# A kernel of attention, experts and two layernorms: weight offsets fetched in the last shared chunks, loops of two engines written out, the last squares on ScalarE

### What is the reference?

```python
x = layernorm(x + attention(x, Wq, bq, Wk, bk, Wv, bv, Wo, bo))     # x: 4 x 512 x 256, float32
# the second half, on 2048 tokens of 256:
probs = softmax(x @ w_gate)                       # 8 experts
topk_w, topk_ids = top_k(probs, 2);  topk_w = topk_w / sum(topk_w)
combine = sum(topk_w[..., None] * one_hot(topk_ids, 8), axis=1)
gu = einsum('th,ehf->etf', x, w_gate_up)          # 2 x 128 wide per expert
eo = einsum('eti,eih->eth', silu(g) * u, w_down)
routed = einsum('te,eth->th', combine, eo)
shared = (silu(g_sh) * u_sh) @ w_sh_down          # g_sh, u_sh = split(x @ w_sh_gate_up), 512 wide each
x = layernorm(x + routed + shared)
```

### What was edited?

Five things change.

- PE reads the weight offsets of all 40 tiles (ten reads of four) inside the shared chunks (2,2) to (3,1), instead of four per ring in the expert stage. The shared chunk (3,1) moves ahead of the first transposes.
- The loops of ACT and DVE over the rings are written out; waits and addresses become constants. SyncE reads a tile's row number ahead of its wait.
- DVE's order in the shared chunks of batch 2 changes: the product (2,0) comes before the row table, the low part of the last batch's x1 later.
- The two rows per token are loaded in 16 transfers of one tile instead of 8 of two.
- For batches 0 to 2 of the second norm the mean comes from sums that the last add accumulates, and the variance from squares on ACT; bn_stats stays for batch 3.

```diff
-        def rstd(v, link, h, fused, work=None):
+        def rstd(v, link, h, fused, work=None, squares=None):
...
                 va, t = (work[:, n] for n in range(2))
-            link(v.tensor_scalar(va, mv[:, h, :, 1], EPS_LN, None, ALU.add))
+            if squares is None:
+                link(v.tensor_scalar(va, mv[:, h, :, 1], EPS_LN, None, ALU.add))
+            else:
+                link(v.tensor_scalar(va, squares, 1.0 / D, EPS_LN, ALU.mult, ALU.add))
...
+            def row_of(j):
...
+                return sp.value_load(row_i[0:1, RING - 1 + j:RING + j], min_val=0, max_val=SPARE)
+            sp.wait_ge(S["rows_out"], 1)
+            first = [sp.snap(row_of(j)) for j in range(RING)]
+            sp.wait_ge(S["pads_in"], 16 * NE)
+            sp.wait_ge(S["spare_in"], 16)
...
+            def load_tile(j, u, row):
+                sp.dma_start(xg[:, u, :], x_scat[bass.ds(row, P), :]).then_inc(xg_in[u], 16)
...
             for b in range(NB):
                 sp.wait_ge(S[f"scattered{b}"], 16 * TOPK * TB)
-            sp.wait_ge(S["pads_in"], 16 * NE)
-            sp.wait_ge(S["spare_in"], 16)
-            sp.wait_ge(S["rows_out"], 1)
-            def load_tile(j, u):
-                if j >= RING:
-                    sp.wait_ge(S["dst_out"], 2 * (j - RING + 1))
-                row = sp.value_load(row_i[0:1, RING - 1 + j:RING + j], min_val=0, max_val=SPARE)
-                sp.dma_start(xg[:, u, :], x_scat[bass.ds(row, P), :]).then_inc(xg_in[u], 16)
-            for j in range(NT):
-                load_tile(j, j % RING)
+            for j in range(RING):
+                load_tile(j, j, first[j])
+            for j in range(RING, NT):
+                row = sp.snap(row_of(j))
+                sp.wait_ge(S["dst_out"], 2 * (j - RING + 1))
+                load_tile(j, j % RING, row)
...
                     sp.wait_ge(S["sdn_mm"], 4)
-                rows = slice(2 * n * UNIT * P, 2 * (n + 1) * UNIT * P)
-                sp.dma_start(pair[n].rearrange("p i j d -> p i (j d)"),
-                             y_scat[rows, :].rearrange("(i p j) d -> p i (j d)", p=P, j=TOPK)).then_inc(pair_in[n], 16)
+                for u in range(UNIT):
+                    i = n * UNIT + u
+                    sp.dma_start(pair[n][:, u].rearrange("p j d -> p (j d)"),
+                                 y_scat[2 * i * P:2 * (i + 1) * P, :].rearrange("(p j) d -> p (j d)", p=P, j=TOPK)
+                                 ).then_inc(pair_in[i], 16)
...
-            def shared_gu(b, c, part=None):
...
+            def fetch_weights():
+                if not at:
+                    pe.wait_ge(S["te_out"], 1)
+                tiles = te_i[0:1, RING - 1 + len(at):RING - 1 + len(at) + RING]
+                _, more = nc.values_load_multi_w_load_instructions(
+                    tiles, engines=[mybir.EngineType.PE], min_val=0, max_val=(NE - 1) * EX_W,
+                    skip_runtime_bounds_check_because="tile_rows holds the expert's number at NE - 1")
+                at.extend(more)
+            def shared_gu(b, c, part=None, fetches=0):
...
                                       k == 0, k == KD - 1)
+                        if g * KD + k >= 2 * KD - fetches:
+                            fetch_weights()
...
             shared_gu(2, 1)
-            shared_gu(2, 2)
-            shared_gu(2, 3)
-            shared_gu(3, 0)
+            shared_gu(2, 2, fetches=1)
+            shared_gu(2, 3, fetches=3)
+            shared_gu(3, 0, fetches=3)
...
-            pe.wait_ge(S["te_out"], 1)
             pe.wait_ge(S["wf_split"], 2 * NCH)
-            at = weights_of(0)
+            shared_gu(3, 1, fetches=3)
             e_transposed(0, 0, 1)
             e_transposed(1, 1, 1)
-            shared_gu(3, 1)
-            pe.wait_ge(S["sh_out"], (NB - 1) * CS + 2)
+            pe.wait_ge(S["sh_out"], (NB - 1) * CS + 1)
             e_gate_up(0, 0, at[0])
             e_transposed(2, 2, 1)
             e_gate_up(1, 1, at[1])
+            pe.wait_ge(S["sh_out"], (NB - 1) * CS + 2)
             e_h_transposed(0, 0)
             e_transposed(3, 3, 1)
...
                     s = i * RING + (v + 2)
                     e_transposed(s + 2, v, i + 2)
-                    e_gate_up(s + 1, (v + 3) % RING, at[RING - 1] if v == 0 else coming[v - 1])
-                    if v == 0:
-                        coming = weights_of(i + 1)
+                    e_gate_up(s + 1, (v + 3) % RING, at[s + 1])
                     e_h_transposed(s, (v + 2) % RING)
-                    e_down(s - 1, (v + 1) % RING, at[v + 1] if v < RING - 1 else coming[0])
-                at = coming
+                    e_down(s - 1, (v + 1) % RING, at[s - 1])
...
             act.wait_ge(S["num_mm"], T)
+            shared_hh(3, 0)
             e_x_hi(0, 0)
             e_x_hi(1, 1)
-            shared_hh(3, 0)
...
             e_h_hi(1, 1)
-            e_y(0, 0, None)
-            for s in range(2, 2 + RING - 1):
-                e_x_hi(s + 2, (s + 2) % RING)
-                e_silu(s + 1, (s + 1) % RING)
-                e_h_hi(s, s % RING)
-                e_y(s - 1, s - 1, None)
-            with act.Fori(0, NT // RING - 2) as i:
-                for v in range(RING):
-                    s = i * RING + (v + RING + 1)
-                    e_x_hi(s + 2, (v + 3) % RING)
-                    e_silu(s + 1, (v + 2) % RING)
-                    e_h_hi(s, (v + 1) % RING)
-                    e_y(s - 1, v, i + 1)
-            for s in range(NT - 3, NT + 1):
+            e_y(0, 0, 0)
+            for s in range(2, NT + 1):
...
+            def squares(b):
+                act.wait_ge(S["mean_out"], b + 1)
+                for t in range(TB):
+                    n = b * TB + t
+                    if n >= len(waste):
+                        act.wait_ge(S["sq_out"], n - len(waste) + 1)
+                    activation(waste[n % len(waste)], x1[:, n, 0:D], ACT.Square, scale=-1.0, bias=mv[:, b, t, 0:1],
+                               accum_out=sq[:, b, t:t + 1]).then_inc(S["sq_out"], 1)
...
+            squares(0)
+            squares(1)
+            for t in range(TB):
+                apply_norm(0, t)
+            squares(2)
+            for b in (1, 2):
+                for t in range(TB):
+                    apply_norm(b, t)
...
             slots(b)
+            shared_lo(1, 3)
             tile_counts()
             tile_table()
-            last_x1_lo()
-            shared_lo(1, 3)
+            shared_h(2, 0)
             tile_rows()
-            shared_h(2, 0)
             tile_offsets()
             shared_lo(2, 0)
-            for c in (1, 2, 3):
-                shared_h(2, c)
-                shared_lo(2, c)
+            shared_h(2, 1)
+            shared_lo(2, 1)
+            last_x1_lo()
+            shared_h(2, 2)
+            shared_lo(2, 2)
+            shared_h(2, 3)
+            shared_lo(2, 3)
             shared_h(3, 0)
...
             def e_tags(j, u):
-                v.scalar_tensor_tensor(dst[:, bass.ds(j, 1)], xg[:, u, D + 1:D + 2], te_f[:, bass.ds(j + (RING - 1), 1)],
+                v.scalar_tensor_tensor(dst[:, j:j + 1], xg[:, u, D + 1:D + 2], te_f[:, j + RING - 1:j + RING],
                                        xg[:, u, D:D + 1], ALU.not_equal, ALU.add).then_inc(S["dst_out"], 1)
...
+            shared_lo(3, 0)
             e_x_lo(0, 0)
             e_x_lo(1, 1)
+            shared_h(3, 1)
             e_tags(0, 0)
             e_tags(1, 1)
-            shared_h(3, 1)
-            shared_lo(3, 0)
...
             e_tags(3, 3)
-            with dve.Fori(0, NT // RING - 1) as i:
-                for w in range(RING):
-                    s = i * RING + (w + 2)
-                    e_x_lo(s + 2, w)
-                    e_h(s + 1, (w + 3) % RING)
-                    e_h_lo(s, (w + 2) % RING)
-                    e_tags(s + 2, w)
+            for s in range(2, NT - 2):
+                e_x_lo(s + 2, (s + 2) % RING)
+                e_h(s + 1, (s + 1) % RING)
+                e_h_lo(s, s % RING)
+                e_tags(s + 2, (s + 2) % RING)
...
             def combine(n):
-                dve.wait_ge(pair_in[n], 16)
                 tiles = range(n * UNIT, (n + 1) * UNIT)
                 for i in tiles:
                     r = x1[:, i, 0:D]
+                    dve.wait_ge(pair_in[i], 16)
                     if i < EARLY_B * TB:
                         dve.wait_ge(S["sres_out"], i + 1)
                     v.tensor_tensor(r, r, pair[n][:, i % UNIT, 1, :], ALU.subtract).then_inc(S["sub_out"], 1)
                 for i in tiles:
                     dve.wait_ge(S["sub_out"], i + 1)
                     r = x1[:, i, 0:D]
-                    v.tensor_tensor(r, pair[n][:, i % UNIT, 0, :], r, ALU.add).then_inc(S["acc_out"], 1)
+                    if i < EARLY_B * TB:
+                        v.scalar_tensor_tensor(r, pair[n][:, i % UNIT, 0, :], 1.0, r, ALU.mult, ALU.add,
```

(54 more changed lines are left out.)

### What does the profiler show before the change?

The page is one execution under the profiler, slowest core; times in us unless marked ns, Lnnn a source line. Parts: engine busy times, 40 slices in busy tenths (PEclk is TensorE's granted clock), DMA queues, the critical chain, the costliest instruction groups (busy, mean ns, idle before and its releaser), DMA issues.

```text
span 262.6 us, 5080 instructions
## 1 busy us (share of the span) xinstructions
PE 224.1 (85%) x1420; PEld 195.1 (74%) x1420; DVE 166.9 (64%) x653; ACT 118.5 (45%) x304; POOL 133.6 (51%) x175
## 2 busy tenths in 40 slices
PE   6699999899989799869997979888888888999800
PEld 2388798798888689658965869788877778799700
DVE  2893465457766778374295477666656666269994
ACT  2352606625443481181102546676656666420343
POOL 0188776694647347417257004455545555604660
PEclk9999999999999999965897999999999999999975
DMA  6954933320203102202135224445453443089224
GB/s 167 378 182 133 319 82 80 88 75 7 76 1 105 61 0 82 82 1 101 61 112 200 77 60 120 140 125 158 134 156 115 144 142 100 9 268 371 85 80 160
DMA packets 21579, 31.75 MB, mean 121 GB/s; under 512 B 3248, under 2 KB 14257, under 8 KB 21556
## 3 DMA queue, kind: packets, MB, share of 16 engines
q1 hardware_dynamic: 17264, 21.44, 26.7%
q0 software_dynamic: 3456, 8.45, 9.0%
q10 hardware_dynamic: 836, 1.58, 1.7%
HBM read 19.72 MB, written 12.78 MB: 124 GB/s over the span
## 4 chain that ended last, share of the span: by engine, by line
PE 61%; DVE 16%; issue 9%; DMA 6%; ACT 3%; POOL 2%; SPq 1%; ACTq 0%; DVEq 0%; POOLq 0%
PE bank L339 11%; PE bank L340 10%; PE bank L341 10%; PE bank L592 3%; PE bank L454 3%; PE bank L608 3%; PE bank L382 3%; PE bank L609 2%; PE bank L612 2%; PE bank L396 2%; DMA v_sb<-y_pairs 2%; DVE stat L1273 2%; PE bank L626 2%; PE bank L442 2%; DMA k_sb<-in_batt 2%
## 5 line engine op out<-in xcount | busy, mean ns | idle before, releaser
L1389 POOL DMA_INDIRECT y_pairs<-x_t,dst x40 | 39.4, 985 | 45.5 <-DVE ew L1213 18.0
L1355 POOL DMA_INDIRECT x_slots<-x,slot x32 | 31.7, 990 | 23.6 <-DVE slot L1104 14.3
L339 PE MATMUL bank<-x1t_hi,wf_hi 128*128 128x512 f32 x64 | 27.9, 436 | 2.4 <-issue 2.4
L608 PE MATMUL bank<-wf_hi,ot_hi 128*128 x80 | 24.3, 326 | 6.2 <-ACT ot_hi L839 4.4
L1205 DVE TENSOR_TENSOR ot_lo<-bank,ot_hi 128x256 fp32r<-128x256 f32 x40 | 16.8, 422 | 19.4 <-ACT ot_hi L839 14.3
L340 PE MATMUL bank<-x1t_lo,wf_hi 128*128 128x512 f32 x64 | 26.9, 421 | 0.0
L341 PE MATMUL bank<-x1t_hi,wf_lo 128*128 128x512 f32 x64 | 26.8, 419 | 0.0
L855 ACT ACTIVATE x_t<-bank,ew 128x256 f32<-128x256 f32 x40 | 19.3, 481 | 12.7 <-PE bank L626 9.8
L1339 POOL TENSOR_TENSOR wf_lo<-stage,wf_hi 128x512 fp32r<-128x512 f32 x18 | 23.4, 1300 | 1.4
L761 ACT ACTIVATE xt_raw<-bank 128x512 f32<-128x512 f32 x16 | 9.5, 596 | 29.4 <-PE bank L341 24.8
L608 PEld LDWEIGHTS bank<-wf_hi,ot_hi 128*128 128x128 f32 x80 | 15.0, 188 | 8.7 <-issue 8.7
(11 more groups left out here) (194 smaller groups left out, 691.1 us busy)
## 6 DMA issues: line engine op xcount, KB each, us to landing
o_sb<-x_slots SPq DMA_DIRECT2D x40, 129.5 KB
stage<-in_wffn SPq DMA_DIRECT2D x18, 256.0 KB, 3.2
x<-in_x SPq DMA_DIRECT2D x4, 512.0 KB, 7.3
out<-x SPq DMA_DIRECT2D x8, 256.0 KB, 2.1
x_slots<-fill SPq DMA_DIRECT2D x9, 129.5 KB, 6.6
x<-in_watt SPq DMA_DIRECT2D x4, 256.0 KB, 6.3
xt_raw<-in_xT ACTq DMA_DIRECT2D x2, 512.0 KB, 3.8
wa_hi<-y_pairs SPq DMA_DIRECT2D x2, 512.0 KB, 6.5
```

What stands on the lines that cost most here:

```text
L339: mm(o, w_hi, m_hi, start=start, stop=False, **more)
L608: mm(o, xe_hi[:, u % 2, k, :], wf_hi[:, n[k]], start=k == 0, stop=False)
L1355: pool.indirect_dma_start(out=x_scat, out_offset=bass.IndirectOffsetOnAxis(ap=slot[:, j, t:t + 1], axis=0), in_=x1[:, t, :], in_offset=Non ...
L1389: pool.indirect_dma_start(out=y_scat, out_offset=bass.IndirectOffsetOnAxis(ap=dst[:, j:j + 1], axis=0), in_=ey[:, u, :], in_offset=None, b ...
```

### How long did it take before?

| what | value |
|---|---|
| median of three runs | 265.53 us (265.34 to 267.08) |
| the profiled execution | 264.67 us, span 262.6 us |
| PE busy | 224.1 us (85%) |
| DVE busy | 166.9 us (64%) |
| ACT busy | 118.5 us (45%) |
| POOL busy | 133.6 us (51%) |
| PE's share of the chain that ended last | 61%, DVE 16%, issue 9%, DMA 6% |

### What did the forecast say?

The prediction took the expert stage's 40 tiles, 1.72 us each on average with a long step once per ring of four, as the main cost. Savings of 10 + 1 + 3 + 1 = 15 us took 265.5 to 250.5 us, range 244 to 258.

### Did it help?

The kernel now needs 0.6% more time.

The kernel after takes 265.69 us (median of 38 runs, 263.94 to 269.25), the kernel before in the same session 265.54 us (38 runs). The ratio is 1.006, with a 95% interval of 1.004 to 1.009: no gain at all, where 15 us were forecast. Some executions of either kernel run a few us longer in a slower state, and since the ratios in this document leave those out, they are not the quotients of the medians. The profiled execution after has a span of 264.5 us, against 262.6 before.

A forecast was written before the change was run, and what follows sets the result against it.

The forecast's parts named there:

- if all of it goes, 36 tiles save 36 x 0.33 = 12 us: Expert stage: the long step's delay goes with the offset fetches and loop turns, saving 12 us, of which 10 counted.
- The rival: Expert stage: ACT's and DVE's written-out code must be fetched, 0.4 us more per tile, giving back 16 us, near 267 us.
- The chunks: Shared chunks: PE's 2.36 us idle and slow matmuls go, less ten fetches near 0.46 us and waiting for rows; 1 us.
- The next limit: Expert stage: 40 sends on POOL, 0.985 us plus about 0.3 us of issue each, some 1.3 us.
- The tail: After the experts: three batches' bn_stats, 1.41 us each, and aggregations leave DVE, 3 us; earlier first tile, 1 us.
- the earlier landing: Tail: a first tile lands before its neighbour, 1 us.

### Why the prediction failed

**The main cause.** The whole change is worth nothing because one part of it costs what the others give. That part is the move of PE's ten reads of weight offsets out of the expert stage into the shared chunks. With these reads put back alone and all the rest of the change kept, the kernel takes 258.05 us, against 265.69 us with the change as it is; the same program a second time took 258.47 us. On the chip of the 258.05 us, three kernels that keep the reads in the chunks and take back another part of the change took 265.86, 266.07 and 266.89 us, and the kernel before 266.1 us (ratio of 258.05 to it 0.967, 0.957 to 0.978). So the move costs some 7.6 us, and the rest of the change gains about 8 us, of which the traces show 5.1: 2.6 in the chunks, 0.3 in the expert stage and 2.2 in the tail. In the traces the move costs 4.5 us in the expert stage (72.5 against 68.0 us from the first to the last send) and 1.85 us in the shared chunks.

**The step that failed: "if all of it goes, 36 tiles save 36 x 0.33 = 12 us", of which 10 us were counted.** It said that the long step in each ring of four tiles came from the offset read and from the turn of the loops on ACT and DVE, and would go with them. Both halves are wrong. With the loops of ACT and DVE put back the kernel takes 265.86 us, no other time than without them. Nor do they matter where the reads are in the ring: the stage is 68.3 us with the loops, in the kernel before, and 68.0 us with them written out. And with the reads out of the ring the delay did not go: it came once in three tiles instead of once in four, and the stage from the first to the last send lost 4.2 us (72.5 against 68.3), at 1.86 us a tile. The prediction had seen that PE shows only 0.46 us of issue in the long step, where 1.4 us were missing, and gave the rest to the loops because it came "once per turn". A period of four tiles fits the loops, but the read and all else that turns with the ring have it too; what releases the waiting instructions would have told more. It is PE. In the trace of the kernel before, the chain of waits spends 1.40 us on two transposes of PE, in place of 0.22, and their semaphore moves 1.2 us after the end of their record. In the kernel after, ACT's silu waits up to 2.4 us for the gate-up matmuls, and DVE and then PE itself for the silu; all of ACT's waits for PE in the stage grew from 14.9 to 27.4 us.

**The rival: written-out code has to be fetched, 0.4 us for each tile, 267 us in the end.** It named nearly the right time for a wrong reason. With both loops back, and so with the short code, the time stays at 265.86 us, and with ACT's alone at 266.89 us. The Trainium skill (Runtime: NRT & Kernel Launch, Instruction fetch mechanics) says that code which runs straight on is fetched ahead and that crossing a block is mostly hidden. This case's runs agree, with 265.69 us for written-out code and 265.86 us for loops. PE's code is written out in every one of these kernels, and its delay doesn't go with code loading either: in the trace of the kernel after no transfer of an instruction queue begins between 195 and 210 us, and PE's signals come late at 202.27 and 208.12 us all the same.

**The chunks, 1 us counted, 0.75 us measured, as a sum of two larger terms.** The forecast was that PE's idle time of 2.36 us for the VectorE product and the slow matmuls behind it go, less ten reads of near 0.46 us. The idle time did go. In the kernel before the stretch ran at a mean clock of 0.94, with 3.4 us at half level (1.2 GHz) behind that idle time, and after the change at full level (2.4 GHz) throughout. Whether the slow matmuls are gone for good is less sure: in the two kernels with loops put back 3.4 us of half level fell into this stretch at 131 us, just after gaps of up to 1.1 us on PE, and it took 28.9 and 29.3 us. With the reads in the ring it takes 25.3 us in place of 27.9, so the reordering is worth 2.6 us in these traces. But the reads took back 1.85 us: each holds PE's queue for 1.0 us, there are up to three in a row with only three matmuls of 0.23 us between them, and the chain of waits shows 1.83 us of issue. At 0.46 us each, as forecast, they would have been 4.6 us, more than twice that. That the sum comes near is luck.

**The next limit, POOL with 0.985 us and some 0.3 us a send, 1.3 us in all.** It was never reached on average: the stage took 1.86 us a send, and 1.74 us with the reads in the ring.

**The tail, 4 us counted (3 for bn_stats on DVE, 1 for the earlier landing), 2.5 us measured in one pair of traces.** In the other traces with this tail it takes 32.3 to 33.5 us, so the gain over the 34.9 before is 1.4 to 2.6 us. The three bn_stats of batches 0 to 2 left DVE, as forecast, and the sums that replace them cost DVE little: an add with its sum follows the last one after 0.35 us. But the end moved to another engine. The timeline of ACT in the kernel after (start, busy us, then as above):

```profile
241.29 0.51 ACT L918 ACTIVATE xt_raw<-x,mv 128x256 f32<-128x256 f32 x1 [4.04 <-DVE mv L1296]
241.71 0.19 ACT L918 ACTIVATION_READ_ACCUMULATOR xt_raw<-x,mv 128x1 f32 x1
...
258.31 2.56 ACT L906 ACTIVATE x<-x,nw 128x256 f32<-128x256 f32 x5 [2.41 <-POOL nw L250]
```

And POOL's in the same kernel, where its first norm begins:

```profile
243.46 0.19 POOL L236 TENSOR_SCALAR nw<-sq 128x4 f32<-128x4 f32 x1 [10.38 <-ACT xt_raw L918]
...
248.38 0.22 POOL L236 TENSOR_SCALAR nw<-sq 128x4 f32<-128x4 f32 x1
```

POOL waits 10.38 us for the squares and then has three inverse square roots of 4.4 to 5.4 us each in a row, to 258.3. ACT waits 2.41 us for the last one. The first tile that lands before its neighbour brought little: DVE's first combining add started 5.8 us after the last send (237.90 - 232.09), as against 6.2 before (233.87 - 227.71), and the second tile's landing is still waited for, 4.30 us in the chain (5.47 before).

**What stays open.** Why the word of PE's matmuls comes late at all, and why more often when the offsets were read in the chunks, is not explained. In the kernel after it comes late once in three tiles: the gate-up matmuls' record ends at 182.55 and ACT acts at 184.74. The Trainium skill (Perfetto Trace Analysis, Tensor Engine Instruction) says that PE's end in a profile is estimated from the size of the instruction, and that the semaphore moves only when PSUM has acknowledged the data. The trace agrees that the two can differ, here by 2.2 us, but the runs don't show what PE does in that time. The missing pause of PE is not the reason by itself: with the chunk reads kept and used, and a read in each ring beside them, the kernel took 263.49 us and the stage 72.0 us, and with the same number of reads, all but the first in the ring, 260.21 and 69.4 us. In all kernels with the slow stage some offsets are held from the chunks on for up to 40 tiles, and the stage starts behind a row of reads; no run tells these two apart. Nor is it the order of the row read and the wait on SyncE, with which the old way gives 266.07 us. That the move of the reads brings the loss is shown; the way in which it does is not.

### What carries over to other kernels?

A short stall that recurs in a pipelined stage is assigned to what releases the waiting instruction in the trace, not to whatever has the same period; and before a saving is multiplied by the number of turns, the cause is taken out alone. When several changes are made at once and the time stays, put back first the one that touches the engine the stage waits for: here one of them hid a gain of 3%. And how long a read holds its queue is not what it costs there: reads of 1.0 us showed 0.46 us of issue each in the ring of the kernel before, and 1.83 us for ten of them in the chunks.

### What was not expected of the hardware?

- A stage of 40 equal steps ran 72.5 us (first to last send) with all reads on PE's queue made ahead of it, and 68.0 us with one of 1.0 us in each ring of four steps, with the same instructions otherwise. With reads at both places it ran 72.0 us.
- A read of four register values on PE takes 1.00 us in the median of ten in both kernels, and it exists only where its values are used: two kernels with added reads that nothing used had ten reads like their base.
- PE's clock fell to the half level (1.2 GHz) at 114 us and stayed there for 13.7 us in the profiled execution of the kernel after and for 3.4 us in that with the reads in the ring, though PE's instructions up to there are the same. Chunk (2,0) began 3.65 us earlier in the latter, which is why stages are compared here and not spans alone.
- On ACT a square of 128x256 with its sum takes 0.49 us from one to the next, and a read of the accumulator of 0.19 us lies within it.
